# Pair products in two 64-column halves, a subtraction in four pieces, and a first layer moved ahead of rows

## The diff under test

`gram` multiplies groups of two samples instead of four: two matmuls with 58 weight columns and 52 moving columns each, one into PSUM partitions from 0, the other into those from 64. A set between two hand-overs holds eight groups of four instead of four, so each copy out takes 208 columns instead of 104, and there are half as many. The subtraction for `low` is made in four instructions of two chunks each, and the picks wait for each. For the last tile, the third layer of tile 1 and the first two parts of tile 2's first layer come ahead of the transposes of banks 2 and 3, and the fourth part comes ahead of the last bank's transpose. The warm-up matmuls after the first id spread are 3 in float32 with 256 columns instead of 6 in bfloat16 with 512. Table rows are laid out with the chunk as the outer index on the host and the same number of bytes is loaded per partition; chunk counts and shares of the engines are the same eight, 5 and 192 columns as before.

```diff
-DVE_CHUNKS = ((0, 1), (2, 3, 4))
-SHARED = 5
-SHARED_COLS = 192
-ACT_COLS = (OH_CHUNKS - SHARED) * B - SHARED_COLS
-WARM_UP = (4, 6)
+DVE_CHUNKS = {8: ((0, 1), (2, 3, 4)), 10: ((0, 1, 2), (3, 4, 5))}
+SHARED_COLS = {8: 192, 10: 368}
+DVE_PARTS = 3
+WARM_UP = (4, 3)
 WEIGHTS_AFTER = 3
 TABLES = 2
 WEIGHTS = 6 * 16
+REST = 4
 NJ = N_SLOTS - 1
-SET_G = 4
+SET_G = 8
+HALF = Q // 2
 SETS = G // SET_G
...
+def rest_pieces(o):
+
+    at = [CHUNKS[o] * r // REST for r in range(REST + 1)]
+    return [slice(at[r], at[r + 1]) for r in range(REST)]
...
-            v = gram_ps[s % GRAM_BANKS][PAD * q:PAD * q + NJ, 0:SET_G * Q * NJ].rearrange("i (g n) -> i g n", g=SET_G)
-            return v[:, :, q * NJ:(q + 1) * NJ].rearrange("i g j -> i j g")
+            v = gram_ps[s % GRAM_BANKS][PAD * q:PAD * q + NJ, 0:SET_G * HALF * NJ]
+            v = v.rearrange("i (g n) -> i g n", g=SET_G)
+            r = q % HALF
+            return v[:, :, r * NJ:(r + 1) * NJ].rearrange("i g j -> i j g")
...
-                    sp.wait_ge(low_ready, o - TABLES + 1)
-                sp.dma_start(table[0:OH_K, o % TABLES], tables[f].rearrange("(p c) d -> p c d", c=OH_CHUNKS)
+                    sp.wait_ge(low_ready, REST * (o - TABLES + 1))
...
-                dve.tensor_tensor(low[0:OH_K, b], table[0:OH_K, o % TABLES], high[0:OH_K, b].bitcast(F32),
-                                  ALU.subtract).then_inc(low_ready, 1)
+                for c in rest_pieces(o):
+                    dve.tensor_tensor(low[:, b, c], table[:, o % TABLES, c], high[:, b, c].bitcast(F32),
+                                      ALU.subtract).then_inc(low_ready, 1)
...
                 else:
-                    pe.wait_ge(low_ready, o + 1)
-                    weights = low[0:OH_K, b]
-                for c in range(OH_CHUNKS):
+                    weights = low[:, b]
+                for c in range(CHUNKS[o]):
                     if part == 0:
-                        if c < SHARED:
-                            made = [c in cs for cs in DVE_CHUNKS].index(True) + 1
+                        if c < shared(o):
+                            made = [c in cs for cs in DVE_CHUNKS[CHUNKS[o]]].index(True) + 1
                         else:
-                            made = len(DVE_CHUNKS) + 1
+                            made = DVE_PARTS
                             pe.wait_ge(onehot_act, o + 1)
-                        pe.wait_ge(onehot_dve, (len(DVE_CHUNKS) + 1) * o + made)
-                    last = pe.matmul(pick_ps[b][:], weights[:, c, :], onehot[0:OH_K, b, c, :],
-                                     start=(c == 0 and part == 0), stop=(c == OH_CHUNKS - 1 and part == 1))
+                        pe.wait_ge(onehot_dve, DVE_PARTS * o + made)
+                    elif c in [piece.start for piece in rest_pieces(o)]:
+                        pe.wait_ge(low_ready, REST * o + [piece.start for piece in rest_pieces(o)].index(c) + 1)
+                    last = pe.matmul(pick_ps[b][:], weights[:, c, :], onehot[:, b, c, :],
+                                     start=(c == 0 and part == 0), stop=(c == CHUNKS[o] - 1 and part == 1))
...
                     for k in range(SET_G):
                         g = s * SET_G + k
-                        group = xt[:, t, Q * g:Q * (g + 1), :]
-
-                        weights = group.rearrange("d q i -> d (q i)")[:, 0:(Q - 1) * PAD + NJ]
-                        last = pe.matmul(gram_ps[s % GRAM_BANKS][0:(Q - 1) * PAD + NJ, k * Q * NJ:(k + 1) * Q * NJ],
-                                         weights, group[:, :, 1:N_SLOTS], start=True, stop=True)
+                        for h in range(Q // HALF):
+                            pair = xt[:, t, Q * g + HALF * h:Q * g + HALF * (h + 1), :]
+
+                            weights = pair.rearrange("d q i -> d (q i)")[:, 0:(HALF - 1) * PAD + NJ]
+                            at = h * HALF * PAD
+                            last = pe.matmul(gram_ps[s % GRAM_BANKS][at:at + (HALF - 1) * PAD + NJ,
+                                                                     k * HALF * NJ:(k + 1) * HALF * NJ],
+                                             weights, pair[:, :, 1:N_SLOTS], start=True, stop=True)
...
+            zeros_f = zeros[:].bitcast(F32)
             for _ in range(WARM_UP[1]):
-                pe.matmul(tr_ps[1][:].rearrange("p s n -> p (s n)"), zeros[:, 0:P], zeros[:], start=True, stop=True)
+                pe.matmul(tr_ps[1][:].rearrange("p s n -> p (s n)")[:, 0:B // 2], zeros_f[:, 0:P], zeros_f, start=True,
+                          stop=True)
...
                     back(t - 1)
+                    if t == TILES - 1:
+                        third_layer(t - 2)
+                        first_layer(t - 1, (0, 2))
                     transposes(t, (2, 3))
-                    third_layer(t - 2)
-                first_layer(t - 1, (0, 2))
+                    if t < TILES - 1:
+                        third_layer(t - 2)
                 if t < TILES - 1:
+                    first_layer(t - 1, (0, 2))
                     transposes(t, range(4, NT))
-                first_layer(t - 1, (1,))
+                first_layer(t - 1, (1, 3))
                 if t == TILES - 1:
                     transposes(t, range(4, NT))
-                first_layer(t - 1, (3,))
                 gram(t)
```

More of the change, by code:

```diff
@@ L35 @@
 ONEHOT = [0, 4, 7, 11, 12, 13, 15, 17, 23]
-OH_CHUNKS = 8
-OH_K = P
-OH_ROWS = OH_K * OH_CHUNKS
+FIELD_ROWS = [1000] * 9
+CHUNKS = [-(-n // P) for n in FIELD_ROWS]
+MAX_CHUNKS = max(CHUNKS)
 GATHERED = [f for f in range(N_FIELDS) if f not in ONEHOT]
@@ L66, with shared, act_cols @@
 NC = 3
+def rest_pieces(o):
+    at = [CHUNKS[o] * r // REST for r in range(REST + 1)]
+    return [slice(at[r], at[r + 1]) for r in range(REST)]
+def shared(o):
+    return DVE_CHUNKS[CHUNKS[o]][-1][-1] + 1
+def act_cols(o):
+    return (CHUNKS[o] - shared(o)) * B - SHARED_COLS[CHUNKS[o]]
 def rect_at(r):
@@ L120, in tower @@
         zeros = sb("zeros", [P, B], BF16)
-        row_of = sb("row_of", [P, OH_CHUNKS], I32)
+        row_of = sb("row_of", [P, MAX_CHUNKS], I32)
         field_of = sb("field_of", [NO, NO], I32)
-        row_f = sb("row_f", [P, OH_CHUNKS])
-        row_neg = sb("row_neg", [P, OH_CHUNKS])
+        row_f = sb("row_f", [P, MAX_CHUNKS])
+        row_neg = sb("row_neg", [P, MAX_CHUNKS])
         field_ids = sb("field_ids", [NO, B], I32)
         field_ids16 = sb("field_ids16", [NO, B], F16)
[L127 to L132, removed]
+        select = sb("select", [NO, NO, P], F16)
+        distance = sb("distance", [P, max(act_cols(o) for o in range(NO))])
+        onehot = sb("onehot", [P, 2, MAX_CHUNKS, B], F32R)
+        table = sb("table", [P, TABLES, MAX_CHUNKS, D])
+        high = sb("high", [P, 2, MAX_CHUNKS, D], F32R)
+        low = sb("low", [P, 2, MAX_CHUNKS, D], F32R)
         tr_ps = [psum(f"tr_ps{i}", [P, 4, P]) for i in range(2)]
@@ L230, in _ @@
                 if o >= TABLES:
-                    sp.wait_ge(low_ready, o - TABLES + 1)
-                sp.dma_start(table[0:OH_K, o % TABLES], tables[f].rearrange("(p c) d -> p c d", c=OH_CHUNKS)
+                    sp.wait_ge(low_ready, REST * (o - TABLES + 1))
+                sp.dma_start(table[:, o % TABLES, 0:CHUNKS[o]], tables[f].rearrange("(p c) d -> p c d", c=CHUNKS[o])
                              ).then_inc(table_in[o % TABLES], 16)
@@ L249, in _ @@
             pool.memset(ident[:], 0.0).then_inc(ident_zero, 1)
-            pool.iota(field_of[:], pattern=[[OH_CHUNKS, NO]], base=0, channel_multiplier=0).then_inc(row_ready, 1)
-            pool.iota(row_of[:], pattern=[[1, OH_CHUNKS]], base=0, channel_multiplier=OH_CHUNKS).then_inc(row_ready, 1)
+            pool.iota(field_of[:], pattern=[[1, NO]], base=0, channel_multiplier=0).then_inc(row_ready, 1)
+            pool.iota(row_of[:], pattern=[[P, MAX_CHUNKS]], base=0, channel_multiplier=1).then_inc(row_ready, 1)
             pool.wait_ge(ident_zero, 1)
@@ L334, in step, with act_part @@
                 gram(t)
-            def act_part(c):
-                return (0, SHARED_COLS) if c == SHARED else ((c - SHARED) * B - SHARED_COLS, 0)
+            def act_part(o, c):
+                cols = SHARED_COLS[CHUNKS[o]]
+                return (0, cols) if c == shared(o) else ((c - shared(o)) * B - cols, 0)
             def onehots(o):
@@ L345, in onehots @@
                     act.wait_ge(onehot_act, o)
[L346 to L349, removed]
+                for c in range(shared(o), CHUNKS[o]):
+                    at, cols = act_part(o, c)
+                    last = act.activation(distance[:, at:at + B - cols], ids_ps_act[o % 2][:, cols:], ACT.Abs,
+                                          bias=row_neg[:, c:c + 1])
                 last.then_inc(distance_ready, 1)
@@ L353, in onehots @@
                 act.wait_ge(table_in[o % TABLES], 16 * (o // TABLES + 1))
-                act.activation(high[0:OH_K, o % 2], table[0:OH_K, o % TABLES], ACT.Copy).then_inc(high_ready, 1)
```

(42 more changed lines are left out.)

## The computation

```python
e = jnp.stack([tbl_f[ids[:, f]] for f in range(26)], axis=1)  # 512 samples, 26 rows of 128
combined = jnp.concatenate([e, dense[:, None, :]], axis=1)
interact = jnp.einsum('bfd,bgd->bfg', combined, combined)
z = interact[:, _TRIU_I, _TRIU_J]                      # 351 products per sample
h = jnp.concatenate([z, dense], axis=1)                # 479
h = jnp.maximum(h @ W_top1 + b_top1, 0.0)              # 512
h = jnp.maximum(h @ W_top2 + b_top2, 0.0)              # 256
y = h @ W_top3                                         # 1
```

## The kernel as it stood

| | before |
|---|---|
| median of 3 runs | 119.99 us (119.89 to 122.87) |
| the profiled execution's own time | 119.19 us |
| its span | 117.1 us |
| TensorE busy | 108.9 us (93%) |
| VectorE, ScalarE, GpSimd busy | 78.5, 75.9, 72.3 us |
| granted TensorE clock | 1.00 throughout |

### One profiled run, no edit

One profiled execution on the slowest core, in us unless ns is written; L12 is line 12 of the kernel. 1 busy time (PEld: TensorE's weight loads), 2 busy tenths in 40 slices (PEclk: granted clock), 3 DMA queues, 4 the chain that ended last, 5 costly groups with the idle time before them and its releaser, 6 DMA issues.

```text
span 117.1 us, 2109 instructions
## 1 busy us (share of the span) xinstructions
PE 108.9 (93%) x720; PEld 88.8 (76%) x720; DVE 78.5 (67%) x159; ACT 75.9 (65%) x173; POOL 72.3 (62%) x76
## 2 busy tenths in 40 slices
PE   5899999989999999998996999999999659999992
PEld 1236668546575588788994999999999559999992
DVE  6599899979999999855576366843568503568121
ACT  5499299999999999956546256651566321556420
POOL 3778877787887877767767777777777730000000
PEclk9999999999999999999999999999999999999999
DMA  4943479937547361112212222113112110000000
GB/s 47 362 141 98 161 241 388 346 104 221 108 167 217 56 225 45 45 45 60 60 45 62 50 50 63 49 45 71 46 45 66 46 45 6 0 0 0 0 6 1
DMA packets 5180, 11.22 MB, mean 96 GB/s; under 512 B 2026, under 2 KB 2538, under 8 KB 5171
## 3 DMA queue, kind: packets, MB, share of 16 engines
q1 hardware_dynamic: 2976, 6.61, 18.0%
q0 software_dynamic: 2176, 4.46, 14.2%
q10 hardware_dynamic: 18, 0.02, 0.1%
HBM read 11.09 MB, written 0.00 MB: 95 GB/s over the span
## 4 chain that ended last, share of the span: by engine, by line
POOL 59%; issue 18%; PE 15%; DMA 4%; DVE 2%; POOLq 1%; ACT 0%; DVEq 0%
POOL rows L262 59%; PE gram_ps L570 6%; DMA rows<-table,ids_sb 2%; PE act_ps L603 2%; PE dve_ps L603 2%; DMA ids_sb<-ids 2%; PE tr_ps L603 1%; POOLq L91 1%; DVE pairs L452 1%; PE top_ps L638 1%; PE dve_ps L625 1%; PE act_ps L625 1%; PE tr_ps L553 1%; PE gram_ps L590 0%; PE tr_ps L582 0%
## 5 line engine op out<-in xcount | busy, mean ns | idle before, releaser
L262 POOL DMA_INDIRECT rows<-table,ids_sb x68 | 71.4, 1050 | 21.9 <-issue 20.4
L570 PE MATMUL gram_ps<-xt 128*122 128x104 f32 x256 | 28.1, 269 | 0.3 <-issue 0.3
L570 PEld LDWEIGHTS gram_ps<-xt 128*122 128x122 f32 x256 | 27.6, 187 | 0.6 <-issue 0.5
L444 DVE COPY gram_sb<-gram_ps 26x104 f32<-26x104 f32 x64 | 17.2, 268 | 10.9 <-PE gram_ps L570 10.5
L290 ACT ACTIVATE gram_sb<-gram_ps 26x104 f32<-26x104 f32 x64 | 15.8, 247 | 11.6 <-PE gram_ps L570 11.2
L537 PE MATMUL gram_ps<-onehot,high 128*128 128x512 f32 x72 | 20.6, 432 | 0.5 <-issue 0.5
L537 PE MATMUL gram_ps<-onehot,low 128*128 128x512 f32 x72 | 18.9, 404 | 0.0
L537 PEld LDWEIGHTS gram_ps<-onehot,high 128*128 128x128 f32 x72 | 13.6, 203 | 5.9 <-issue 1.7
L537 PEld LDWEIGHTS gram_ps<-onehot,low 128*128 128x128 f32 x72 | 12.9, 188 | 5.5 <-issue 3.1
L426 DVE TENSOR_TENSOR onehot<-dve_ps,row_f 128x1024 fp32r<-128x1024 f32 (+1 forms) x10 | 14.4, 1483 | 1.5 <-PE act_ps L514 1.2
L412 DVE COPY xt<-tr_ps 128x512 f32<-128x512 f32 (+3 forms) x12 | 7.2, 604 | 10.0 <-PE tr_ps L553 10.0
(11 more groups left out here) (72 smaller groups left out, 104.0 us busy)
## 6 DMA issues: line engine op xcount, KB each, us to landing
table<-table SPq DMA_DIRECT2D x9, 512.0 KB, 4.0
rows<-table,ids_sb POOLq DMA_INDIRECT x68, 2.6
w1p_sb<-w_pairs SPq DMA_DIRECT2D x1, 768.0 KB
w_sb<-w SPq DMA_DIRECT2D x1, 512.0 KB
dense_sb<-dense SPq DMA_DIRECT2D x1, 256.0 KB, 5.0
w1d_sb<-w_dense SPq DMA_DIRECT2D x1, 256.0 KB
ids_sb<-ids SPq DMA_DIRECT2D x1, 52.0 KB, 1.9
field_ids<-ids_by_field ACTq DMA_DIRECT2D x1, 18.0 KB
```

The lines of the kernel that those rows point to most:

```text
L262: pool.indirect_dma_start(rows[:, t, s - 1, :], None, tables[f], bass.IndirectOffsetOnAxis(ids_sb[:, t, f:f + 1], 0)).then_inc(gathered[t] ...
L444: last = dve.tensor_copy(gram_block(s, q), gram_block_ps(s, q))
L570: last = pe.matmul(gram_ps[s % GRAM_BANKS][0:(Q - 1) * PAD + NJ, k * Q * NJ:(k + 1) * Q * NJ], weights, group[:, :, 1:N_SLOTS], start=True ...
```

## Forecast, written ahead of the run

The prediction took TensorE, with little to spare beyond a 2.56 us wait for the last rows, as the bound: 119.99 less 1.3 for the earlier last transpose plus 0.2 for copies, about 118.9 us, range 115.4 to 121.8 us.

## Measured

Change in run time: -7.5%.

| | before | after |
|---|---|---|
| median | 119.94 us (119.89 to 122.87, 4 runs) | 111.33 us (110.23 to 112.88, 4 runs) |
| ratio | | 0.925, 95% interval 0.918 to 0.933 |
| profiled execution, its span | 119.19, 117.1 us | 112.88, 110.5 us |
| TensorE busy (records) | 108.9 us (720) | 100.3 us (976) |
| pair products of one tile, full clock | 7.0 us | 3.62 us |

The kernel is 7.5% faster; the ratio is taken without the slow run of each kernel (122.87 and 112.88 us). The profiled execution is the longest of the four: TensorE's granted clock averaged 0.969 in it and 1.00 in the fastest one (110.23 us, span 107.3). The page of the changed kernel: busy time, the 40 slices, the shares of the chain that ended last, and the groups that answer to those shown of before.

The account below looks back on a forecast made before the run.

Parts of the forecast that it names:

- no gain from the halves: Pair products: halves double the count to 128 records at about 0.054 us, paced by the load, 6.9 us per tile again.
- the way to be faster by far: Pair products on two array halves overlap, loads included: some 4 us instead of 7, end near 115.5 us; chance 0.32.
- my sum: Whole kernel: 119.99 less 1.3 for the earlier last transpose plus 0.2 for the last copies, about 118.9 us.
- The reason: Subtraction: GpSimd's gather issues get in between the four instructions, so rows arrive 2 to 4 us earlier.
- TensorE as the limit once rows come early: Tiles stage: with earlier rows TensorE itself limits, so the last transpose comes only about 1.3 us earlier.
- The new order: Last tile: half of 12 first-layer matmuls moved into the wait for rows, last transpose about 0.5 us earlier.
- The last copies: Copies out of pair products: half as many, twice as wide; the last pair grows, about 0.2 us more at the end.

## Review

### Why the prediction was wrong

The kernel went from 119.94 to 111.33 us. I had forecast 118.9 us, in a range from 115.4 to 121.8: the right side, but an eighth of the gain.

**The main cause.** The change works on two limits that stood close together, the arrival of the gathered rows and TensorE's own work, and only both together bring the time down: the pieces let the rows come earlier, and the short products let TensorE be ready for them. TensorE's work was cut by 3.4 us per tile (pair products 7.0 to 3.62 us), and the last gather is issued 5.2 us earlier (93.81 to 88.57 us). With the halves alone the kernel took 120.09 us and with the pieces alone 118.57 us, on a chip where the kernel before took 118.89 us at full clock; with halves and the new order but one subtraction it took 117.38 us, with halves and pieces but the old order 114.00 us, with all three 111.33 us. The pieces and the new order without the halves were not tried.

**The step that failed: no gain from the halves.** I took the weight load as the pace of the products and gave each half the time of half a load, 0.054 us, so 6.9 us per tile again. Measured: 0.028 us a record. Within one half the pace was near my figure: with the same narrow matmuls, all of one half ahead of all of the other, a tile took 5.85 us, 0.046 us a record. What I missed is that a matmul and its load into one half of the array proceed beside those of the other half when the two take turns. That loads overlap one another too is worked out and not seen: four loads of 128 columns took 0.53 us beside matmuls of one moving column, which makes a load of 58 columns an estimated 0.06 us, above the 0.046 us measured within one half and twice the 0.028 us of a whole record by turns. I named the overlap as the way to be faster by far, with 4 us for the products, but put only 0.32 on a time more than 2% lower and reckoned it at 115.5 us, from one tile's saving alone (118.9 less 3 is 115.9). The saving in the earlier tiles, which lets TensorE be ready for the early rows, was not in it: the start of the last products moved by 5.6 us where my sum had 1.3, and these 4.3 us take 115.9 to 111.6 us. The Trainium skill, "TensorE: Matmul & The Clock Gate", section "Part 3: Packing small matmuls — row/col tiling", says that small matmuls whose outputs start in different column groups run concurrently; the two orders here, 3.62 and 5.85 us, agree.

**The rows came 5.2 us earlier, not 2 to 4.** The reason was right: gather issues beside a subtraction took 1.02 to 1.43 us, where in the kernel before seven of the nine took 1.77 to 2.06 us. The first 51 us of the changed kernel hold 37 issues, those of before 33. The Trainium skill, "SBUF — State Buffer", section "Summary: rules for kernel authors", says that of a VectorE operation with two SBUF inputs and a GpSimd operation that reads SBUF the second one blocks until the first is done; the trace agrees, since before a gather issue of 1.79 us ended 0.82 us behind the subtraction that it met. For the pieces it holds only in part: with the products in another order an issue of 1.67 us that met the second piece ended 0.82 us behind the fourth, so it did not get in at the next gap.

**TensorE as the limit once rows come early.** I said that the start of the last products would then move by only 1.3 us. With the pieces alone TensorE was indeed the limit, and the start moved by 0.5 us in the profile. The 1.3 us failed with the short products: TensorE then waited 3.3 us for rows, and the start moved by 5.6 us, the whole gain of the gathers.

**The new order.** I gave it 0.5 us, the time of the moved matmuls against a fixed wait, and counted 12 first-layer matmuls between the last rows and the last transpose. The timeline of before has 18, three groups of six (one of them is shown with the rows of before):

```profile
96.00 0.91 PE L603 MATMUL act_ps<-pairs_t,w1p_sb 128*128 128x128 f32 x6
...
97.42 0.83 PE L603 MATMUL act_ps<-pairs_t,w1p_sb 128*128 128x128 f32 x6
...
98.08 0.27 PE L553 MATMUL tr_ps<-ident,rows 128*128 128x128 f32 x1
```

At full clock, from the transposes of the last rows to the last products, it was 3.8 us before and 2.7 us in the run with the new order and the products one half after the other: 1.1 us and not 0.5. With the old order put back the kernel took 114.00 us. Its last products start 2.6 us later, because the matmuls behind the wait ran at half the clock, but they then run at full clock, and the profiled runs are only 0.5 us apart; the 2.7 us between the medians come with a clock that fell for longer in all runs of the old order (mean 0.970 and less) than in three of four of the new (0.981 to 1.00). **The last copies** cost 0.2 us more, as estimated.

**What I had not considered: the clock.** The longer wait of 3.3 us brought the granted clock to 0.50 from 91.1 to 98.0 us and the last products to 5.76 instead of 3.62 us. With the wait filled by matmuls of zeros the clock stayed at 1.00 and the store was issued 2.1 us earlier. The median was still 111.60 us: the store itself took 1.4 us longer, and the changed kernel's median comes from runs in which the clock had fallen less than in its profile or not at all.

### What to carry to other kernels

When two limits stand within a few us of each other, as a wait of 2.56 us in 117 shows, cost a change that touches both as a pair; each alone may measure as next to nothing (120.09 and 118.57 us against 118.89) and both together as 5.9 us (119.89 to 114.00 with the old order of work), with the new order as 8.6 us. For matmuls with few weight and few moving columns, let neighbours in the instruction order write different halves of the partitions. An engine that works beside the critical one is worth looking at in the page's longest single instructions: here some 0.85 us in GpSimd's issues, lost in each of seven tables, were 5 us at the end.

### What the runs showed of the hardware

- Two float32 streams of 58 weight and 52 moving columns, by turns into PSUM partitions from 0 and from 64, take 0.028 us a record; the same, one half after the other, 0.046 us; one of 122 and 104 columns 0.109 us.
- A gather issue met by a VectorE subtraction of two SBUF operands takes 1.8 us instead of 0.94. With four pieces of 0.42 us it takes 1.02 to 1.43 us in the changed kernel, and in another run, at other offsets, 1.65 to 1.67 us and once 2.26 us.
- After 3.3 us without a matmul the granted clock fell to 0.50 for 6.9 us; after 2.56 us in the profile of before it did not, but six of seven runs of that kernel on another chip had a mean granted clock of 0.97 to 0.99. The length of the wait alone does not tell: with the halves alone the clock was low behind a wait of 2.98 us, and with one subtraction it was 1.00 behind one of 3.25 us.
- Eight picks took 3.78 us until about 12 us into the changed kernel and until 16 us with the halves or the pieces alone, where later ones take 2.1 us; in one run they took 2.14 us from the first. This is so although the row of the granted clock shows full speed there.
